# Weighed rows made on VectorE in mid-step, and a batch's closing ReLU and sum moved behind the next batch's tile 1

## The chip, the cores and the metric

One core of one Trainium2 chip runs the kernel. The metric is the device time of one execution in microseconds (us), as the median of several runs. All times of instructions are from one profiled execution of the same kernel.

## The reference

Eight independent batches. Each has 2048 nodes with 64 channels and one dense float32 matrix adj of 2048 x 2048. Two residual layers are computed in turn:

```
h  = relu(layernorm(x))
K  = 0.5 * (adj + adj^T) * sigmoid(U @ U^T)         # layer 0
d  = rsqrt(max(K.sum(-1), 1e-12))
x  = x + w_scale * (K * d[:,None] * d[None,:]) @ h

h  = relu(layernorm(x)) @ W                         # layer 1
e  = a_src . leaky(h)[i] + a_dst . leaky(h)[j]
dj = 0.8 * adj + 0.2 * e
att = softmax over axis 1 (i) of where(dj > 0, dj, -1e12)
x  = x + relu(att @ h)
```

The softmax sums over i, so with j on the partitions it is one row sum for each node j. Dividing by that sum can be done to row j of h in place of column j of att: that row is the "weighed row" of this case.

## The kernel before

**Tiles.** The nodes are 16 tiles of 128. For layer 0, the matrix K of a batch is made in 16 rows of blocks (row r holds the blocks c >= r; the blocks to the left of the diagonal are transposes of blocks made before). For layer 1, tile j is 128 nodes j on the partitions by all 2048 nodes i.

**Layer 0, row r.** SyncE loads a pair of blocks (adj and its transpose) into one of 3 buffers `pair`. VectorE adds the two halves (`make_row`, L456) and multiplies by the gate, with a row sum (L465). TensorE transposes the blocks above the diagonal (`turn_row`, L837), ScalarE copies them to `left` with row sums (`left_row`, L674). VectorE adds up the degree (`degree`, L475 and L478), GpSimd raises it to -0.5 (`invert_degree`, L334) and scales a row of normed x (`scale_row`, L351), and TensorE multiplies the row into `acc0` (`multiply_row`, L859). Row r's transposes stand next to row r-2's product.

**Layer 1, tile j.** SyncE loads tile j of the transposed matrix into one of 4 buffers `adjt`. VectorE makes the logits in two halves with a running minimum (`logits`, L537 and L539) and the shift (`shifts`, L559). ScalarE applies a steep function (`steepen`, L741), then the exponential with its row sum (`exponentials`, L749). VectorE clamps the sum (`total`, L565) and inverts it (`invert`, L570). GpSimd multiplies 128 x 64 of `hidden` by it (`weigh`, L361). TensorE multiplies that weighed row with the tile into `acc1` (`gather_row`, L958), which also sets the buffer of the tile free for tile j+4.

**One step of a batch b** runs over j = 1 to 15, and each engine has its own fixed order, written out by hand. In step j VectorE makes the logits of tile j while ScalarE takes the exponential of tile j-1 and TensorE gathers tile j-2. Beside this, layer 0 of the batches ahead goes on, by two tables:

```python
ROWS_AT = {1: [7, 8], 2: [9], 3: [10, 11], 4: [12], 5: [13, 14], 6: [15], 7: [16, 17]}
NEXT_AT = {10: [1, 2], 11: [3], 12: [4], 13: [5], 14: [6]}
MAKE_NEXT_AT = {8: [0], 9: [1], 10: [2], 11: [3], 12: [4], 13: [5], 14: [6], 15: [7]}
```

Steps 1 to 7 finish rows 7 to 15 of batch b+1 (rows 8 to 15 are made there), and steps 8 to 15 make rows 0 to 7 of batch b+2, turn rows 1 to 6 of it, and carry batch b+1 from layer 0 to layer 1: `residual` (L496, L499) in step 8, the centring, the hidden product, variance, columns and source rows (L894 to L948, L937) in steps 9 to 15. GpSimd also centres, norms (`normalize`, L372 and L375) and, at the end of a step, sums the rows of isolated nodes (`lone`: one product over 128 x 1024, L389, then four halvings, L394) for `gather_lone` (L966).

**The end of a batch.** VectorE makes the logits of tile 0 of batch b+1, clamps and inverts tile 15's sum, makes tile 0's shift, turns the hidden rows of b+1 out of PSUM (`hidden_out`, L522; it waits until the last weighed row and lone's first product have read the old ones), then `finish(b)` (L527: ReLU of `acc1` plus x1, 128 x 1024), then the next step begins with the logits of tile 1. GpSimd's order there is `weigh(14)`, `lone`, `weigh(15)`. TensorE's is source rows, `gather_row(14)`, `hidden_nodes` (L948), `gather_row(15)`, `gather_lone`, and then row 7 of the next step. TensorE's first gather of the next batch waits for `finish(b)`. SyncE stores the output behind that and only then goes on with the loads of the next step.

What sets the order of the work is each engine's own queue, and semaphores between them (`s_e` exponentials made, `s_z` sums inverted, `s_hz` weighed rows made, `s_mm1` tiles gathered, `s_acc1`, `s_out`, `s_lsm` lone sum made).

## Time and profile before

| what | value |
|---|---|
| median of 3 runs | 1109.33 us (1104.61 to 1109.52) |
| profiled execution, its own time | 1118.89 us |
| its span | 1117.1 us |
| granted TensorE clock, mean | 0.901 of full speed |
| TensorE busy | 876.7 us, 78% of the span |
| VectorE busy | 819.6 us, 73% |
| ScalarE busy | 744.9 us, 67% |
| GpSimd busy | 470.2 us, 42% |
| DMA | 290.64 MB, mean 260 GB/s |

The span runs from the first to the last instruction; the execution's own time is 1.8 us more. The profiled execution took 9.6 us (0.9%) longer than the median of the runs without a profile. Busy shares are means over stages with different limits, so no single one of them names the bound. In rows of the trace, PE is TensorE, DVE is VectorE, ACT is ScalarE, POOL is GpSimd. A time in brackets is idle time of the engine just ahead of the instruction, with what ended it.

### The profile page before, as it was taken

The page shows a single profiled execution, that of the slowest core. Times are in us where ns is not written, and L with a number is a line of the kernel's source. Part 1 is how long each engine was busy: PE and PEld are TensorE (multiplying, and loading weights), DVE is VectorE, ACT ScalarE, POOL GpSimd, SP SyncE. Part 2 cuts the span into 40 slices and gives each one's busy share as a digit, 9 for nine tenths or more (in the row PEclk, how much of TensorE's full clock was granted, in tenths as well). Part 3 has the DMA queues.
Part 4 walks back from the last instruction along what each step waited for, and adds up shares of the span by engine and source line. Part 5 has one row for each costly group of instructions (what it writes and reads, how often), then busy time and mean ns, then how long its engine had stood idle before and what let it go on. Part 6 is the DMA issues. An engine that isn't in the chain of part 4 may idle for free.

```text
span 1117.1 us, 13719 instructions
## 1 busy us (share of the span) xinstructions
PE 876.7 (78%) x4304; PEld 410.7 (37%) x4304; DVE 819.6 (73%) x1850; ACT 744.9 (67%) x1090; POOL 470.2 (42%) x469
## 2 busy tenths in 40 slices
PE   7878658977797878977789667977789778987565
PEld 3434523432343333433334323433344324443111
DVE  6744379599686897589676996689775997665664
ACT  5434126857588566957578575866668666888796
POOL 3451245325642554425542465425643354434222
PEclk9989678978999889979889999998889989987779
DMA  8644666778767885869747986778857787546563
GB/s 319 250 144 161 254 235 244 269 278 325 278 230 303 309 333 210 302 261 336 299 165 281 368 305 236 292 267 332 300 197 288 291 325 287 189 153 224 208 237 120
DMA packets 49785, 290.64 MB, mean 260 GB/s; under 512 B 5536, under 2 KB 7712, under 8 KB 23072
## 3 DMA queue, kind: packets, MB, share of 16 engines
q1 hardware_dynamic: 49712, 289.76, 69.6%
q8 instruction: 34, 0.56, 0.2%
q14 instruction: 39, 0.32, 0.1%
HBM read 285.54 MB, written 4.19 MB: 259 GB/s over the span
## 4 chain that ended last, share of the span: by engine, by line
issue 30%; PE 21%; DVE 20%; POOL 17%; DMA 7%; ACT 4%; POOLq 0%; SPq 0%; ACTq 0%; DVEq 0%
PE acc L958 7%; POOL weighed L361 7%; DVE k_rows L456 6%; DVE k_rows L465 5%; DMA pair<-adj_pairs 5%; DVE adjt L537 4%; POOL deg_inv L334 3%; PE acc L859 3%; POOL scaled L351 3%; POOL left L394 2%; PE work L914 2%; PE work L1004 2%; POOL left L389 2%; PE work L837 2%; PE work L904 1%
## 5 line engine op out<-in xcount | busy, mean ns | idle before, releaser
L958 PE MATMUL acc<-adjt,weighed 128*64 128x512 f32 x1024 | 298.6, 706 | 109.0 <-POOL weighed L361 109.0
L674 ACT ACTIVATE left<-work 128x512 f32<-128x512 f32 (+3 forms) x288 | 149.1, 523 | 204.8 <-PE work L837 203.9
L361 POOL TENSOR_SCALAR weighed<-hidden,total_sum 128x64 f32<-128x64 f32 x128 | 148.8, 1163 | 321.6 <-DVE total_sum L570 307.3
L741 ACT ACTIVATE adjt<-adjt,edge 128x2048 f32<-128x2048 f32 x128 | 255.6, 1997 | 41.4 <-DVE low_b L539 41.4
L749 ACT ACTIVATE adjt<-adjt,shift 128x2048 f32<-128x2048 f32 x128 | 256.0, 2000 | 4.3
L334 POOL TENSOR_TENSOR deg_inv<-deg,minus_half 128x1 f32<-128x1 f32 x128 | 114.2, 893 | 273.0 <-DVE deg L478 270.9
L859 PE MATMUL acc<-left,scaled 128*64 128x512 f32 (+3 forms) x576 | 168.8, 556 | 33.6 <-POOL scaled L351 33.6
L837 PE MATMUL work<-cst,k_rows 128*128 128x128 f32 x960 | 150.1, 290 | 55.0 <-DVE deg_part L465 48.9
L859 PE MATMUL acc<-k_rows,scaled 128*64 128x512 f32 (+3 forms) x640 | 188.1, 587 | 3.6 <-POOL scaled L351 3.6
L456 DVE TENSOR_TENSOR k_rows<-pair 128x1024 f32<-128x1024 f32 (+1 forms) x192 | 176.9, 944 | 18.6 <-PE work L837 9.7
L465 DVE CUSTOM_DVE_ANT_0 k_rows<-k_rows,gate 128x1024 f32<-128x1024 f32 (+1 forms) x192 | 185.3, 990 | 2.5 <-ACT gate L793 0.3
L537 DVE CUSTOM_DVE_ANT_0 adjt<-adjt,src_row 128x1024 f32<-128x1024 f32 x128 | 157.0, 1226 | 31.7 <-DMA adjt<-adj_t 15.9
L837 PEld LDWEIGHTS work<-cst,k_rows 128*128 128x128 f32 x960 | 107.5, 146 | 185.5 <-issue 104.9
L958 PEld LDWEIGHTS acc<-adjt,weighed 128*64 128x64 f32 x1024 | 72.6, 153 | 247.2 <-POOL weighed L361 149.4
L539 DVE CUSTOM_DVE_ANT_0 adjt<-adjt,exps 128x1024 f32<-128x1024 f32 x128 | 155.8, 1217 | 0.0
L565 DVE TENSOR_SCALAR total_sum<-total_sum 128x1 f32<-128x1 f32 x128 | 19.1, 150 | 90.3 <-ACT adjt L749 90.2
L859 PEld LDWEIGHTS acc<-k_rows,scaled 128*64 128x64 f32 x640 | 67.8, 151 | 45.6 <-issue 31.6
L351 POOL TENSOR_SCALAR scaled<-x_norm,deg_inv 128x64 f32<-128x64 f32 x128 | 79.0, 617 | 7.9 <-PE acc L859 2.3
L859 PEld LDWEIGHTS acc<-left,scaled 128*64 128x64 f32 x576 | 45.3, 141 | 95.6 <-issue 57.5
L674 ACT ACTIVATION_READ_ACCUMULATOR left<-work 128x1 f32 x288 | 58.0, 202 | 0.0
L475 DVE TENSOR_REDUCE deg<-deg_part 128x1 f32<-128x4 f32 (+3 forms) x128 | 19.4, 151 | 50.9 <-ACT left L674 50.4
L937 PE MATMUL work<-cst,cols 128*128 128x128 f32 x256 | 35.1, 295 | 7.1 <-ACT src_row L731 6.3
(71 smaller groups left out, 723.3 us busy)
## 6 DMA issues: line engine op xcount, KB each, us to landing
adjt<-adj_t SPq DMA_DIRECT2D x128, 1024.0 KB, 5.0
pair<-adj_pairs SPq DMA_DIRECT2D x80, 1024.0 KB, 7.5
pair<-adj_pairs SPq DMA_DIRECT2D x16, 896.0 KB, 6.0
pair<-adj_pairs SPq DMA_DIRECT2D x16, 768.0 KB, 7.0
pair<-adj_pairs SPq DMA_DIRECT2D x16, 640.0 KB, 3.7
pair<-adj_pairs SPq DMA_DIRECT2D x16, 512.0 KB, 3.6
pair<-adj_pairs SPq DMA_DIRECT2D x16, 384.0 KB, 3.6
x_norm<-x_rows SPq DMA_DIRECT2D x8, 512.0 KB, 8.2
```

The costliest lines, as they stand in the source:

```text
L334: nc.gpsimd.tensor_tensor(deg_inv[:, r:r + 1], deg[:, r:r + 1], minus_half[:, :], ALU.pow).then_inc(s_deg, 1)
L361: nc.gpsimd.tensor_scalar(weighed[j % 2][:, :], hidden[:, j * CH:(j + 1) * CH], total_inv[:, j:j + 1], None, ALU.mult).then_inc(s_hz, 1)
L456: nc.vector.tensor_tensor(k_rows[:, at:at + w], p[:, 0:w], p[:, w:2 * w], ALU.add).then_inc(s_sum, 1)
L465: nc.vector.tensor_tensor_reduce(k, k, gate[:, GATE_AT[r] + at:GATE_AT[r] + at + w], 0.5, 0.0, ALU.mult, ALU.add, deg_part[:, col:col + 1] ...
L537: nc.vector.tensor_tensor_reduce(a[:, 0:ROW], a[:, 0:ROW], src_row[:, 0:ROW], -0.8, 3.0e38, ALU.add, ALU.min, low[:, j:j + 1]).then_inc(s_ ...
L539: nc.vector.tensor_tensor_reduce(a[:, ROW:NODES], a[:, ROW:NODES], exps[:, :], -0.8, 3.0e38, ALU.add, ALU.min, low_b[:, j:j + 1]).then_inc ...
L674: nc.scalar.activation(left[:, at:at + w], bank(k)[:, 0:w], ACT.Identity, accum_out=deg_part[:, 6 * r + 2 + g:6 * r + 3 + g]).then_inc(s_d ...
L741: nc.scalar.activation(a, a, ACT.Prelu, bias=edges_of[b % 2][:, j:j + 1], scale=-1.0, alpha=STEEP).then_inc(s_steep, 1)
L749: nc.scalar.activation(a, a, ACT.Exp, bias=shift[:, j:j + 1], accum_out=total_sum[:, j:j + 1]).then_inc(s_e, 1)
L837: t = pe.transpose(bank(k)[:, (c % 4) * P:(c % 4 + 1) * P], k_rows[:, at:at + P], ident)
L859: m = pe.matmul(acc[:, a - lo:z - lo], lw, rhs, start=(r == 0), stop=(r == TILES - 1 and n == len(parts) - 1))
L958: m = pe.matmul(chunk_of(acc1, q), weighed[j % 2][:, :], adjt[j % ADJT_SLOTS][:, q * CHUNK:(q + 1) * CHUNK], start=(j == 0), stop=False)
```

## The change

Five edits:
1. The weighed row moves from GpSimd to VectorE: `weigh` now clamps, inverts and multiplies in one go. GpSimd's three calls are gone.
2. It moves in time. Before, the sum of tile j-1 was clamped at the end of step j. Now clamp, inverse and product stand in mid-step j: behind the first of the step's rows and behind the additions (`sum_row`) of the row being made for b+2, but ahead of that row's gate product (`gate_row`). In steps 8 to 15 that is between L456 and L465.
3. A step's second row (`rows[1:]`), in steps 1, 3, 5, 7 and 10, now stands behind this point, so behind the wait for tile j-1's exponential.
4. `finish(b-1)` moves behind the logits and shift of tile 1 of batch b. The last batch's stays at its end.
5. The store of the output moves on SyncE from the end of a step to the next step's j = 1, behind the load that waits for row 8's sum, and ahead of the loads of j = 2.

```diff
--- before.py
+++ after.py
@@ -286,6 +286,8 @@
                 for j in range(1, TILES):
                     if l0:
                         load_pairs_behind(b + 1, units_of_rows(r for r in ROWS_AT.get(j, []) if UNIT <= r < TILES), not more)
+                    if j == 1 and b > 0:
+                        store(b - 1)
                     if j >= 2:
                         load_adjt_behind(b, j - 2, not l0)
                     if more:
@@ -297,6 +299,8 @@
                 load_adjt_behind(b, TILES - 2, not l0)
                 if l0:
                     load_adjt_behind(b, TILES - 1, False)
+
+            def store(b):
                 sp.wait_ge(s_out, b + 1)
                 sp.dma_start(out[b, :, :], x1[b % 2]).then_inc(s_stored, 16)
 
@@ -321,6 +325,7 @@
                 step(b, True, True)
             step(BATCH - 2, True, False)
             step(BATCH - 1, False, False)
+            store(BATCH - 1)
             sp.wait_ge(s_stored, 16 * BATCH)
 
 
@@ -351,16 +356,6 @@
                 nc.gpsimd.tensor_scalar(scaled[r % 2][:, :], x_norms[b % 2][:, r * CH:(r + 1) * CH],
                                         deg_inv[:, r:r + 1], 0.0, ALU.mult, ALU.max).then_inc(s_scaled, 1)
 
-            def weigh(b, j):
-
-                pool.wait_ge(s_z, TILES * b + j + 1)
-                if j == 0:
-                    pool.wait_ge(s_drained, WORK_AT[b, "nodes"] + 2)
-                if j >= 2:
-                    pool.wait_ge(s_mm1, TILES * b + j - 1)
-                nc.gpsimd.tensor_scalar(weighed[j % 2][:, :], hidden[:, j * CH:(j + 1) * CH],
-                                        total_inv[:, j:j + 1], None, ALU.mult).then_inc(s_hz, 1)
-
             def center(n):
                 pool.wait_ge(s_mean, n + 1)
                 x_norm = x_norms[n % 2]
@@ -397,8 +392,6 @@
 
             def step(b, l0, more):
                 for j in range(1, TILES):
-                    if j >= 2:
-                        weigh(b, j - 2)
                     for n, r in rows_of(b, j):
                         row(n, r)
                     if l0 and j == J_STD:
@@ -407,9 +400,7 @@
                         center(b + 3)
                     if j == TILES - 1 and b + 3 < BATCH:
                         normalize(b + 3)
-                weigh(b, TILES - 2)
                 lone(b)
-                weigh(b, TILES - 1)
 
             nc.gpsimd.memset(minus_half[:, :], -0.5).then_inc(s_const, 1)
             pool.wait_ge(s_const, 2)
@@ -437,7 +428,7 @@
 
         @block.vector
         def _(dve):
-            def make_row(b, r):
+            def sum_row(b, r):
 
                 for n in UNITS_OF[r]:
                     _, c0, c1 = UNITS[n]
@@ -454,6 +445,9 @@
                     at, w = K_AT[r] + (c0 - r) * P, (c1 - c0) * P
                     p = pair[n % PAIR_SLOTS]
                     nc.vector.tensor_tensor(k_rows[:, at:at + w], p[:, 0:w], p[:, w:2 * w], ALU.add).then_inc(s_sum, 1)
+
+            def gate_row(b, r):
+
                 for n in UNITS_OF[r]:
                     _, c0, c1 = UNITS[n]
                     dve.wait_ge(s_sum, len(UNITS) * b + n + 1)
@@ -466,6 +460,10 @@
                                                    0.5, 0.0, ALU.mult, ALU.add,
                                                    deg_part[:, col:col + 1]).then_inc(s_k, 1)
 
+            def make_row(b, r):
+                sum_row(b, r)
+                gate_row(b, r)
+
             def degree(b, r):
 
                 if r >= 1:
@@ -559,15 +557,20 @@
                 nc.vector.tensor_scalar(shift[:, j:j + 1], low[:, j:j + 1], low_b[:, j:j + 1], edges_of[b % 2][:, j:j + 1],
                                         ALU.min, ALU.subtract).then_inc(s_v, 1)
 
-            def total(b, j):
+            def weigh(b, j):
 
                 dve.wait_ge(s_e, TILES * b + j + 1)
                 nc.vector.tensor_scalar(total_sum[:, j:j + 1], total_sum[:, j:j + 1], TINY, None,
                                         ALU.max).then_inc(s_z1, 1)
-
-            def invert(b, j):
                 dve.wait_ge(s_z1, TILES * b + j + 1)
                 nc.vector.reciprocal(total_inv[:, j:j + 1], total_sum[:, j:j + 1]).then_inc(s_z, 1)
+                dve.wait_ge(s_z, TILES * b + j + 1)
+                if j == 0:
+                    dve.wait_ge(s_drained, WORK_AT[b, "nodes"] + 2)
+                if j >= 2:
+                    dve.wait_ge(s_mm1, TILES * b + j - 1)
+                nc.vector.tensor_scalar(weighed[j % 2][:, :], hidden[:, j * CH:(j + 1) * CH],
+                                        total_inv[:, j:j + 1], None, ALU.mult).then_inc(s_hz, 1)
 
             def flags(b):
 
@@ -577,10 +580,10 @@
             def step(b, l0, more):
                 for j in range(1, TILES):
                     rows = rows_of(b, j)
-                    if j >= 2:
-                        invert(b, j - 2)
                     logits(b, j)
                     shifts(b, j)
+                    if j == 1 and b > 0:
+                        finish(b - 1)
                     if l0 and j == J_RESID:
                         residual(b + 1)
                     if l0 and j == J_EDGE:
@@ -588,29 +591,35 @@
                         edges(b + 1)
                     if j == TILES - 1:
                         flags(b)
-                    for n, r in rows:
+                    made = MAKE_NEXT_AT.get(j, []) if more else []
+                    for n, r in rows[:1]:
                         if UNIT <= r < TILES:
                             make_row(n, r)
                         if 1 <= r <= TILES:
                             degree(n, r - 1)
                     if j == J_NEXT and b + 3 < BATCH:
                         mean(b + 3)
-                    if more:
-                        for r in MAKE_NEXT_AT.get(j, []):
-                            make_row(b + 2, r)
+                    for r in made:
+                        sum_row(b + 2, r)
+                    weigh(b, j - 1)
+                    for r in made:
+                        gate_row(b + 2, r)
+                    for n, r in rows[1:]:
+                        if UNIT <= r < TILES:
+                            make_row(n, r)
+                        if 1 <= r <= TILES:
+                            degree(n, r - 1)
                     if j == J_NEXT + 3 and b + 3 < BATCH:
                         variance(b + 3)
-                    total(b, j - 1)
-                invert(b, TILES - 2)
                 if l0:
                     logits(b + 1, 0)
-                total(b, TILES - 1)
-                invert(b, TILES - 1)
+                weigh(b, TILES - 1)
                 if l0:
                     shifts(b + 1, 0)
                 if l0:
                     hidden_out(b + 1)
-                finish(b)
+                else:
+                    finish(b)
 
 
             nc.vector.memset(src_row[:, :], 0.0).then_inc(s_zero, 1)
```

## Rows read from the trace of the kernel before

**Rows 1.** Busy time by stretch: us, engine busy (instructions), PEclk, DMA share, GB/s.

```profile
555.50:610.25 54.75, 50.56 (x288) 25.24 (x290) 38.28 (x100) 42.57 (x77) 21.15 (x27) 0.94 0.66 240
610.25:674.84 64.59, 44.35 (x212) 19.79 (x208) 62.51 (x128) 43.16 (x52) 32.80 (x25) 0.95 0.85 326
```

**Rows 2.** Waits, engine line <- what ended them: us in total, times, longest; whole span.

```profile
PE acc L958 <- POOL weighed L361: 109.0, 68, 5.7
```

**Rows 3.** DVE in order of time, end of two batches: start us, us, instruction [idle before].

```profile
544.74 1.22 DVE L539 CUSTOM_DVE_ANT_0 adjt<-adjt,exps 128x1024 f32<-128x1024 f32 x1
...
673.69 1.22 DVE L539 CUSTOM_DVE_ANT_0 adjt<-adjt,exps 128x1024 f32<-128x1024 f32 x1
...
679.13 1.29 DVE L522 TENSOR_TENSOR hidden<-work,std_inv 128x512 f32<-128x512 f32 x2 [3.73 <-POOL weighed L361]
...
682.80 1.23 DVE L527 SCALAR_TENSOR_TENSOR src_row<-acc,src_row 128x1024 f32<-128x1024 f32 x1 [2.38 <-PE acc L966]
...
686.54 0.15 DVE L475 TENSOR_REDUCE deg<-deg_part 128x1 f32<-128x4 f32 x1
```

**Rows 4.** PE in order of time, the same ends of batches, same columns.

```profile
562.48 1.97 PE L859 MATMUL acc<-left,scaled 128*64 128x512 f32 x4 [3.17 <-POOL scaled L351]
...
669.73 2.02 PE L937 MATMUL work<-cst,cols 128*128 128x128 f32 x16 [1.57 <-ACT src_row L731]
672.77 1.94 PE L958 MATMUL acc<-adjt,weighed 128*64 128x512 f32 x8 [1.02 <-POOL weighed L361]
674.64 2.05 PE L948 MATMUL work<-cst,left 128*128 128x128 f32 x16
679.10 1.94 PE L958 MATMUL acc<-adjt,weighed 128*64 128x512 f32 x8 [2.40 <-POOL weighed L361]
680.87 1.89 PE L966 MATMUL acc<-uniform,left 128*64 128x512 f32 x8
...
689.74 1.07 PE L859 MATMUL acc<-left,scaled 128*64 128x512 f32 x4 [3.17 <-POOL scaled L351]
```

**Rows 5.** POOL in order of time, the same stretch.

```profile
669.15 2.60 POOL L375 TENSOR_TENSOR x_norm<-x_norm,ln_var 128x1024 f32<-128x1024 f32 x1
...
672.68 2.84 POOL L389 TENSOR_TENSOR left<-hidden,flag 128x1024 f32<-128x1024 f32 x1
675.61 3.02 POOL L394 TENSOR_TENSOR left<-left 128x512 f32<-128x512 f32 x4
678.60 0.44 POOL L361 TENSOR_SCALAR weighed<-hidden,total_sum 128x64 f32<-128x64 f32 x1
...
688.58 1.10 POOL L351 TENSOR_SCALAR scaled<-x_norm,deg_inv 128x64 f32<-128x64 f32 x1
```

**Rows 6.** What ended VectorE's idle time ahead of L527, whole span: us, times.

```profile
  PE acc L966: 27.3, 8
```

**Rows 7.** DVE's groups by form: count | busy us, mean ns | idle before.

```profile
L490 DVE TENSOR_SCALAR ln_var<-ln_var 128x16 f32<-128x16 f32 x8 | 1.4, 175 | 0.3
L559 DVE TENSOR_SCALAR shift<-low,low_b,edge 128x1 f32<-128x1 f32 x128 | 34.9, 273 | 4.4
```

**Rows 8.** DVE in order of time: the same gate product alone and beside POOL's L375.

```profile
172.30 0.31 DVE L465 CUSTOM_DVE_ANT_0 k_rows<-k_rows,gate 128x128 f32<-128x128 f32 x1
...
669.92 1.98 DVE L465 CUSTOM_DVE_ANT_0 k_rows<-k_rows,gate 128x128 f32<-128x128 f32 x1
```

**Rows 9.** ACT in order of time, step 14: the exponential of tile 13.

```profile
658.58 2.00 ACT L749 ACTIVATE adjt<-adjt,shift 128x2048 f32<-128x2048 f32 x1
```

**Rows 10.** DVE in order of time, step 14: the sums of row 6.

```profile
660.00 1.55 DVE L456 TENSOR_TENSOR k_rows<-pair 128x1024 f32<-128x1024 f32 x2
```

**Rows 11.** DVE in order of time: the finish of the last two batches.

```profile
1038.96 1.22 DVE L527 SCALAR_TENSOR_TENSOR x<-acc,x 128x1024 f32<-128x1024 f32 x1 [2.38 <-PE acc L966]
...
1112.83 1.22 DVE L527 SCALAR_TENSOR_TENSOR src_row<-acc,src_row 128x1024 f32<-128x1024 f32 x1 [5.58 <-PE acc L966]
```

**Rows 12.** Waits in the last batch, 1039 to 1117 us.

```profile
DVE adjt L537 <- DMA adjt<-adj_t: 7.8, 6, 2.2
```

## The prediction

> **What bounds the kernel now.** I began with the busy time by stretch, because the shares over the whole span (78%, 73%) name no bound. A full batch has three stretches. In steps 1 to 7 TensorE is busy 50.56 of 54.75 us and VectorE only 38.28; in steps 8 to 15 VectorE is busy 62.51 of 64.59 us and TensorE only 44.35 [rows 1]. Between them lies the end of the batch, where nobody is full. The totals of waits come next: TensorE's products stand idle 109.0 us for weighed rows [rows 2], which looks like the prize. It is mostly not, as nearly all of those waits fall where VectorE is the bound and TensorE has time to spare. The place to read is the end of a batch, engine by engine, in order of time.
>
> I count from T, the start of the last logits half of batch b+1's tile 0 (673.69, or 544.74 one batch before) [rows 3], and to the product of row 6, whose start (689.74 or 562.48) opens the stretch in which TensorE never rests [rows 4]. That is 16.05 us in one batch and 17.74 in the other. In between: GpSimd ends `normalize` at 671.75, makes lone's sums until 678.60, and only then the weighed row 15, 0.44 us [rows 5]. TensorE waits 2.40 us for that row, then runs the lone product from 680.87 on. VectorE waits 3.73 us for the same row before `hidden_out`, then 2.38 us for the lone product before `finish`, and only after it comes the degree of row 6 (686.54), from which GpSimd needs until 689.68 for the scaled row on which TensorE has waited 3.17 us [rows 3 to 5]. The eight waits ahead of `finish` sum to 27.3 us [rows 6]; the last is 5.58, four are like this 2.38, and three 4.08. The six full ends (b = 0 to 5) split into three of 17.7 us and three of 16.05.
>
> **The change, part by part: the end of a batch.** TensorE ends its source rows at 671.75, T-1.94 [rows 4]. Tile 14's weighed row is now made in mid-step 15 and long there, so the gather follows at once (1.94), then `hidden_nodes` (2.05), to T+2.0. Tile 15: VectorE clamps at T+1.15 and needs three short instructions, to about T+1.75, so its row is ready and gather 15 runs from T+2.0 to T+3.95. The lone sum must be there by then. GpSimd can start it at 671.75, T-1.94, and its two parts took 2.84 and 3.02 [rows 5], so it ends at T+3.95. Lone product (1.89): T+5.8. From its end at 682.76 TensorE before took until 686.57 (689.74 less the wait of 3.17) for row 7's turns and product and row 8's turns, 3.8 us [rows 4]: it is ready at T+9.6.
>
> VectorE meanwhile: `hidden_out` from T+2.0 to T+3.3 (1.29), logits and shift of tile 1 to T+5.9 (two halves of 1.22 and a short one), `finish` finds its product done and ends at T+7.1 (1.23), degree at T+7.45 [rows 3]. Before, it took 2.8 us from there to the scaled row (686.87 to 689.68), with both GpSimd instructions held up (1.10 for the second) [rows 5]. Now the short instructions of `weigh` stand behind the degree, in which GpSimd's first gets through; I take 2.2 and get T+9.7. **The end shrinks from 16.05 to 9.7, and from 17.74 to 9.7**: 6.35 and 8.04 us, three times each, 43.2 us.
>
> **The weighed row on VectorE.** Clamp and inverse only move. New is one product of 128 x 64 with a pointer scalar for each tile. No row shows it. 16 columns take 175 ns, and an instruction with pointer scalars 273 ns [rows 7]. Tails overlap, so from below it is 0; from above 0.3 us unhindered. I take 0.22, nearest to the first. In steps 1 to 7 VectorE has 16 us of idle time [rows 1] to cover it; without that cover it would cost 1.5 us a batch. In steps 8 to 14 nothing covers it: 7 x 0.22 = 1.5 us a batch.
> The Trainium skill (VectorE: DVE Perf Modes, The TRN2 errata) gives 58 cycles plus one for each pair of columns, by which it would be an estimated 0.09 us, and the six batches would cost 5 us less.
>
> **What GpSimd does in its freed time.** `lone` no longer stands behind weighed row 14. Before, its first product started at 672.68, beside VectorE's L537, and was itself slowed [rows 5]. Now it follows `normalize` directly. A gate product of 0.31 us took 1.98 beside `normalize`, ending just as that ended [rows 8]: it was shut out for 1.67 us. So lone's product may shut VectorE out once more, for up to one such piece. From below this is 0 (GpSimd pays, as before), from above 2 x 1.67 a batch. I take 1.6, one piece. With 1.5 above: 3.1 us x 6 = 18.6 us.
>
> **The moved wait.** The wait for tile j-1's exponential now stands ahead of gate products and of a step's second row. Queued behind it are L465, then TensorE's turns of the next row, then ScalarE's copies, then the next exponential. It costs nothing while the exponential is there when the additions end. The tightest full step is 14: exponential done at 660.58 [rows 9], additions done at 661.55 [rows 10]; clamp and inverse no longer stand ahead of the step (two instructions, some 0.3), so 0.6 us of cover remain. In steps 3 and 5 the second row comes about 0.8 us later; TensorE works off a queue there, so 0. Step 10's second degree is needed one step later, so 0.
>
> **The queues.** On SyncE the store moves behind one load's wait and ahead of the loads of step 2. Its buffer is refilled in step 4, tens of us later: 0. TensorE's gather 0 waits for `finish` at T+7.1 and stands behind row 9's turns, after T+13: 0. On GpSimd three calls go: 0 but for the above.
>
> **The last two batches.** From 6 to 7 VectorE's wait of 2.38 and the 1.22 of `finish` leave the path to tile 1 [rows 11]: 3.6 us. In batch 7 six waits for `adjt` sum to 7.8 us [rows 12]; a tile's buffer comes free when it is gathered, and the weighed row comes up to 1 us earlier, so I take 2 of them. At the very end the last weighed row no longer stands behind lone: of the wait of 5.58 [rows 11], 1.5. Together 7.1.
>
> **The sum:** 43.2 - 18.6 + 7.1 = 31.7 us. The profiled execution, 1118.9, would be 1087; the median lies 9.6 below that, and 1109.3 - 31.7 gives **1077.6, so 1077**.
>
> **Rivals.**
> *More of it is won.* GpSimd's pieces fall into VectorE's gaps (no 1.6) and the product costs 0.1: 43.2 - 4.2 + 7.1 + 2 = 48 less, 1061. For it: L537 has waited for ScalarE's copies there anyway. Against: GpSimd's 128 x 1024 pieces now stand back to back.
> *The pair of ports.* Each VectorE product may itself be shut out by GpSimd, and twice so at lone: 3.3 + 7 x 0.3, and weighed row 15 late by lone's first halving, under half of its 3.02 us, 1.4: 6.8 in place of 3.1 a batch, 22 less gain, 1099. The row for it is the same 1.98 against 0.31 [rows 8]; it concerns an operation with two tensors in, and the new one has one.
> The Trainium skill (SBUF — State Buffer, Who interferes with whom) says that a VectorE `tensor_scalar` from SBUF to SBUF can also use the port pair shared with GpSimd, and that whoever issues first blocks the other for the whole instruction. By that rule this rival has its mechanism; the trace agrees for two inputs only.
> *Slower.* The loop gate product, turns, copies, exponential, weighed row, gate product closes in steps 11 to 14. It decides once the exponential comes later than its cover; with a slow clock in TensorE's gathers ahead of the turns it could be 3 us late. With covers of 1.9, 1.3, 1.4 and 0.6 us (the first three read like that of step 14) that costs 1.1 + 1.7 + 1.6 + 2.4 = 6.8 us a batch, 41 us: 1109.3 - 31.7 + 41 = 1119. Against: weighed rows now come earlier, so gathers do too, and TensorE has 20 us of slack [rows 1].
> *The change doesn't do it.* If the ends are given back to the next wait, tile loads or the copies of ScalarE (42.57 of 54.75 us busy [rows 1]), only the last batches and a little remain: 1105.
>
> **How the numbers follow.** Chances: the forecast 0.60, more 0.10, ports 0.15, given back 0.08, slower 0.07. The range holds the forecast, its bounds, and most of the two cases beside it: 1061 to 1097. A measurement here tells 0.5% from nothing, 5.5 us. Faster by more than that: 0.60 + 0.10 + 0.14 = 0.84, with 1104 as the edge; same 0.09; slower 0.07.
>
> **What would show it.** Right: T to row 6's product near 9.7 us; no VectorE idle time ahead of `hidden_out` over 0.5; `finish` without a wait; weighed rows of 0.2 to 0.3 us on VectorE; the stretch of steps 8 to 15 some 3 us longer; one more stretched VectorE instruction beside lone's product. TensorE's stretch as long as before. Wrong: VectorE idle ahead of L565 in steps 8 to 14, TensorE's rows 9 to 15 with new waits, or the gain at the ends found again as waits on `adjt`.

## The result, and the profile after

| | before | after |
|---|---|---|
| median | 1106.97 us (4 runs, 1100.88 to 1109.52) | 1056.95 us (4 runs, 1055.16 to 1058.67) |
| ratio | | 0.9556, 95% interval 0.9509 to 0.9603 |
| profiled execution, span | 1118.89, 1117.1 us | 1057.69, 1055.6 us |

The change saves 50 us. The forecast was 1077 with a range down to 1061, so the time lies below the range: the direction was right, the size was not. The two profiles differ by 61.5 us of span, as the profiled execution of before was 12 us above its median and that of after is not.

The page of the kernel after: busy time by engine, and the chain that ended last.

```profile
PE 857.1 (81%) x4304; PEld 416.5 (39%) x4304; DVE 855.8 (81%) x1978; ACT 743.9 (70%) x1090; POOL 376.2 (36%) x341
...
PE 35%; DVE 27%; issue 15%; ACT 12%; POOL 8%; DMA 2%; ACTq 0%; POOLq 0%; SPq 0%; DVEq 0%
```

In the kernel before, that chain was 30% issue, 17% POOL and 7% DMA. VectorE now works 36 us more in all (819.6 before), GpSimd 94 us less.

**An end of a batch.** VectorE in order of time, end of batch 3 (start, duration, instruction). T, the start of the second logits half of the next batch's tile 0, is 644.74.

```profile
639.11 1.51 DVE L572 TENSOR_SCALAR weighed<-hidden,total_sum 128x64 f32<-128x64 f32 x1
640.55 1.21 DVE L459 CUSTOM_DVE_ANT_0 k_rows<-k_rows,gate 128x1024 f32<-128x1024 f32 x1
...
641.69 1.98 DVE L459 CUSTOM_DVE_ANT_0 k_rows<-k_rows,gate 128x128 f32<-128x128 f32 x1
...
644.74 1.21 DVE L537 CUSTOM_DVE_ANT_0 adjt<-adjt,exps 128x1024 f32<-128x1024 f32 x1
...
646.26 0.55 DVE L572 TENSOR_SCALAR weighed<-hidden,total_sum 128x64 f32<-128x64 f32 x1
...
646.91 1.28 DVE L520 TENSOR_TENSOR hidden<-work,std_inv 128x512 f32<-128x512 f32 x2
...
650.81 1.23 DVE L525 SCALAR_TENSOR_TENSOR src_row<-acc,src_row 128x1024 f32<-128x1024 f32 x1
...
652.13 0.15 DVE L476 TENSOR_SCALAR deg<-deg 128x1 f32<-128x1 f32 x1
...
652.58 0.25 DVE L572 TENSOR_SCALAR weighed<-hidden,total_sum 128x64 f32<-128x64 f32 x1
```

`hidden_out` (L520) and `finish` (L525) carry no idle time in brackets, where they had 3.73 and 2.38 us [rows 3]. TensorE in the same stretch:

```profile
645.12 2.05 PE L957 MATMUL work<-cst,left 128*128 128x128 f32 x16
647.10 1.94 PE L967 MATMUL acc<-adjt,weighed 128*64 128x512 f32 x8
648.87 1.89 PE L975 MATMUL acc<-uniform,left 128*64 128x512 f32 x8
650.69 0.98 PE L846 MATMUL work<-cst,k_rows 128*128 128x128 f32 x7
...
654.50 1.07 PE L868 MATMUL acc<-left,scaled 128*64 128x512 f32 x4
```

TensorE runs from the gather through the lone product to row 6's product (654.50, T+9.76) without a wait; before, it had two there, 2.40 and 3.17 us [rows 4]. GpSimd there:

```profile
638.66 1.91 POOL L370 TENSOR_TENSOR x_norm<-x_norm,ln_var 128x1024 f32<-128x1024 f32 x1
640.54 2.98 POOL L384 TENSOR_TENSOR left<-hidden,flag 128x1024 f32<-128x1024 f32 x1
643.60 4.11 POOL L389 TENSOR_TENSOR left<-left 128x512 f32<-128x512 f32 x4
```

VectorE's product of tile 14 began 0.45 us after `normalize` (L370) and ended just as that did: 1.51 us in place of 0.25. The small gate product behind it (128x128) took 1.98 us and ended just as the first lone product (L384) did. Both were shut out.

**The stretch of steps 8 to 15** runs from `residual` to T. Here are its six full copies in the kernel before, by engine (us, busy with instructions in the order TensorE, its weight loads, VectorE, ScalarE, GpSimd; then the granted clock, DMA share and GB/s; the second and the fourth stretch and the sum):

```profile
351.82:417.60 65.78, 48.76 (x209) 21.37 (x206) 59.56 (x126) 42.61 (x51) 31.53 (x25) 0.84 0.82 313
...
610.25:673.69 63.44, 43.20 (x208) 19.45 (x205) 61.35 (x124) 42.48 (x51) 31.65 (x25) 0.95 0.85 325
...
sum 387.01, PE 282.67 PEld 124.49 DVE 358.81 ACT 254.36 POOL 184.66; mean PE 47.11 PEld 20.75 DVE 59.80 ACT 42.39 POOL 30.78
```

and the same six after, the first line and the sum:

```profile
221.62:286.29 64.67, 46.43 (x211) 22.17 (x206) 63.44 (x132) 42.75 (x51) 28.81 (x18) 0.89 0.86 333
...
sum 387.82, PE 282.56 PEld 135.23 DVE 378.04 ACT 256.44 POOL 169.87; mean PE 47.09 PEld 22.54 DVE 63.01 ACT 42.74 POOL 28.31
```

This is the main reading. VectorE works 19.2 us more (358.81 to 378.04), and the stretches are only 0.8 us longer. Its idle time fell from 28.2 to 9.8 us.

**The accounts** (us, before to after, from the two traces):

| part | before | after | gain | forecast |
|---|---|---|---|---|
| six ends, T to row 6's product | 99.6 | 57.1 | 42.5 | 43.2 |
| six TensorE stretches, from there to `residual` | 277.2 | 268.5 | 8.7 | 0 |
| six VectorE stretches | 387.0 | 387.8 | -0.8 | -18.6 |
| from the last T to the end | 83.9 | 76.0 | 7.9 | 7.1 for all three |
| batch 6's own stretch to the last T | 45.9 | 44.5 | 1.4 | |
| first T to the first `residual` behind it | 88.9 | 86.4 | 2.5 | |

The sum is 62.2; 0.7 us are lost ahead of the first T, which leaves the 61.5 of the two spans.

### The profile page after: what moved, and what is told of

Its sections match the earlier page's. It is cut to its first block, busy times and chain, and to the rows that moved or that the text cites. A ratio compares the mean times of both kernels' runs of the same rounds, so it can differ in the third digit from the quotient of the medians.

```text
span 1055.6 us, 13719 instructions
## 1 busy us (share of the span) xinstructions
PE 857.1 (81%) x4304; PEld 416.5 (39%) x4304; DVE 855.8 (81%) x1978; ACT 743.9 (70%) x1090; POOL 376.2 (36%) x341
## 4 chain that ended last, share of the span: by engine, by line
PE 35%; DVE 27%; issue 15%; ACT 12%; POOL 8%; DMA 2%; ACTq 0%; POOLq 0%; SPq 0%; DVEq 0%
PE acc L868 12%; PE acc L967 8%; DVE k_rows L459 8%; DVE k_rows L447 8%; PE work L846 7%; ACT adjt L750 6%; DVE adjt L535 5%; ACT adjt L758 3%; ACT left L683 2%; POOL ln_var L367 2%; PE work L1013 2%; POOL scaled L356 2%; PE work L946 2%; PE work L895 1%; POOL deg_inv L339 1%
## 5 line engine op out<-in xcount | busy, mean ns | idle before, releaser
L967 PE MATMUL acc<-adjt,weighed 128*64 128x512 f32 x1024 | 283.7, 675 | 36.9 <-DVE weighed L572 36.8
L339 POOL TENSOR_TENSOR deg_inv<-deg,minus_half 128x1 f32<-128x1 f32 x128 | 130.2, 1017 | 495.7 <-DVE deg L476 493.6
L846 PE MATMUL work<-cst,k_rows 128*128 128x128 f32 x960 | 148.3, 288 | 71.1 <-DVE deg_part L459 65.8
L846 PEld LDWEIGHTS work<-cst,k_rows 128*128 128x128 f32 x960 | 106.5, 145 | 200.8 <-DVE deg_part L459 111.5
L459 DVE CUSTOM_DVE_ANT_0 k_rows<-k_rows,gate 128x1024 f32<-128x1024 f32 (+1 forms) x192 | 182.3, 974 | 2.8 <-ACT gate L802 0.6
L868 PE MATMUL acc<-k_rows,scaled 128*64 128x512 f32 (+3 forms) x640 | 180.7, 569 | 3.6 <-POOL scaled L356 3.6
L868 PE MATMUL acc<-left,scaled 128*64 128x512 f32 (+3 forms) x576 | 163.7, 544 | 14.1 <-POOL scaled L356 13.8
L535 DVE CUSTOM_DVE_ANT_0 adjt<-adjt,src_row 128x1024 f32<-128x1024 f32 x128 | 157.5, 1231 | 17.5 <-ACT exps L740 10.3
L967 PEld LDWEIGHTS acc<-adjt,weighed 128*64 128x64 f32 x1024 | 72.1, 149 | 167.4 <-issue 101.3
L356 POOL TENSOR_SCALAR scaled<-x_norm,deg_inv 128x64 f32<-128x64 f32 x128 | 106.5, 832 | 13.3 <-PE acc L868 2.3
L868 PEld LDWEIGHTS acc<-k_rows,scaled 128*64 128x64 f32 x640 | 65.1, 144 | 42.0 <-issue 27.5
L563 DVE TENSOR_SCALAR total_sum<-total_sum 128x1 f32<-128x1 f32 x128 | 19.1, 150 | 75.3 <-ACT adjt L758 75.3
L946 PE MATMUL work<-cst,cols 128*128 128x128 f32 x256 | 41.6, 330 | 25.0 <-ACT src_row L740 24.3
L384 POOL TENSOR_TENSOR left<-hidden,flag 128x1024 f32<-128x1024 f32 x8 | 21.5, 2689 | 91.3 <-DVE flag L578 91.3
L946 PEld LDWEIGHTS work<-cst,cols 128*128 128x128 f32 x256 | 38.4, 237 | 37.5 <-issue 36.8
```

The source lines that it names most:

```text
L339: nc.gpsimd.tensor_tensor(deg_inv[:, r:r + 1], deg[:, r:r + 1], minus_half[:, :], ALU.pow).then_inc(s_deg, 1)
L356: nc.gpsimd.tensor_scalar(scaled[r % 2][:, :], x_norms[b % 2][:, r * CH:(r + 1) * CH], deg_inv[:, r:r + 1], 0.0, ALU.mult, ALU.max).then_i ...
L459: nc.vector.tensor_tensor_reduce(k, k, gate[:, GATE_AT[r] + at:GATE_AT[r] + at + w], 0.5, 0.0, ALU.mult, ALU.add, deg_part[:, col:col + 1] ...
L535: nc.vector.tensor_tensor_reduce(a[:, 0:ROW], a[:, 0:ROW], src_row[:, 0:ROW], -0.8, 3.0e38, ALU.add, ALU.min, low[:, j:j + 1]).then_inc(s_ ...
L846: t = pe.transpose(bank(k)[:, (c % 4) * P:(c % 4 + 1) * P], k_rows[:, at:at + P], ident)
L868: m = pe.matmul(acc[:, a - lo:z - lo], lw, rhs, start=(r == 0), stop=(r == TILES - 1 and n == len(parts) - 1))
```

## Experiments

Each ratio is to the kernel before as it ran beside that run (medians of 1106.6 to 1111.9 us), with its 95% interval. Where two kernels are compared in us, the medians are meant, and the changed kernel's is 1056.95. "Stretches" are the six VectorE stretches and "ends" the six ends.

**e1_end_only**: the kernel before with edits 4 and 5 alone.

```diff
                     shifts(b, j)
+                    if j == 1 and b > 0:
+                        finish(b - 1)
...
-                finish(b)
+                else:
+                    finish(b)
```

> The kernel before, with only finish and the store moved behind the next batch's tile 1; weighed rows stay on GpSimd. The theory of parts: VectorE still waits for weighed row 15 ahead of hidden_out (T+5.4), but no longer for the lone product; from T (start of the second logits half of tile 0) to row 6's product 13.6 us in place of 16.05 or 17.7; about 18 us less over six batches and 3 in the last two: 1087 us. Steps 8 to 15 keep their waits (step 10 for ScalarE's copies, some for pair loads). The rival, that moving finish is the whole change: 1060 or less.

Measured: 1088.12 us, 0.9843 [0.9756, 0.9929]. The ends sum to 82.6 us, the stretches to 386.8 with 24.8 us of idle time. So `finish` alone is worth some 17 us, nearly all of it at the ends, and it leaves the stretches as they were.

**e2_rows_only**: the changed kernel without edits 4 and 5.

```diff
                     shifts(b, j)
-                    if j == 1 and b > 0:
-                        finish(b - 1)
...
                     hidden_out(b + 1)
-                else:
-                    finish(b)
+                finish(b)
```

> The changed kernel with finish and the store put back to the end of the batch. The theory of parts: hidden_out without a wait, then finish waits for the lone product until T+6, tile 1's logits after it; T to row 6's product about 12.4 us; 6 x 2.7 and some 3 in the last batches more than the changed kernel's 1057: 1077 us. Steps 8 to 15 as in the changed kernel (no wait in step 10). The rival, that the weighed rows give nothing by themselves: 1100.

Measured: 1083.62 us, 0.9792 [0.9731, 0.9853]. The ends sum to 71.1 us. The stretches are 388.7 us with 379.7 busy and 9.1 idle, as in the changed kernel. The time is 6.6 us over what was expected. TensorE's stretches, which the expectation left as they were, took 274.8 us, 6.3 more than in the changed kernel: four of the six ran at a granted clock of 0.96 to 0.97. The two halves of the change are worth about 1.6% and 2.1% alone and 4.4% together. That the idle time went belongs to the weighed rows.

**e3_gpsimd_mid**: the changed kernel, with the product back on GpSimd. In GpSimd's order it now stands in step j behind the scaling of the step's first row, and tile 15's stands behind `lone`; the code shows only the product itself.

```diff
-                nc.vector.tensor_scalar(weighed[j % 2][:, :], hidden[:, j * CH:(j + 1) * CH],
+                nc.gpsimd.tensor_scalar(weighed[j % 2][:, :], hidden[:, j * CH:(j + 1) * CH],
                                         total_inv[:, j:j + 1], None, ALU.mult).then_inc(s_hz, 1)
...
```

> The changed kernel, but the product of 128 x 64 stays on GpSimd: clamp and inverse in mid-step on VectorE, GpSimd's product behind them, weighed row 15 behind lone. Tells the time of the weighed row from its engine. If it is the time: steps 8 to 15 have no wait in step 10 or for pair loads, and save the product on VectorE (6 x 1.5) and perhaps its shut-outs; the end is 13.6 us as row 15 stands behind lone, 24 more: 1057 + 24 - 12 = 1069. If it is the engine: the waits are all back, 1087 or more.

Measured: 1121.84 us, 1.0156 [1.0083, 1.0228], slower than before, and far from what was expected. Where VectorE was idle, over the whole span (us in total, times, longest):

```profile
DVE total_sum L578 <- ACT adjt L766: 117.8, 56, 5.6
...
DVE adjt L550 <- issue: 19.0, 6, 3.5
```

The clamp waited 75.3 us for the exponentials in the changed kernel and waits 117.8 here; in the six stretches it was 0.9 and is 26.7. The stretches take 405.6 us with 352.6 busy. The early place of the clamp did not pay with the product at this place on GpSimd; another place in GpSimd's order was not tried.

**e4_vector_late**: the changed kernel, with `weigh` at the end of a step and rows made in one go, as before.

```diff
-                    for r in made:
-                        sum_row(b + 2, r)
-                    weigh(b, j - 1)
-                    for r in made:
-                        gate_row(b + 2, r)
+                    for r in made:
+                        make_row(b + 2, r)
...
+                    weigh(b, j - 1)
```

> The changed kernel with clamp, inverse and product on VectorE, but at the end of the step and with a step's rows together as before. If the waits in steps 8 to 15 (18 us in the trace of before: 9.5 in step 10, 8.5 for pair loads) went because the rows are ready in mid-step, they come back here: 1075. If the engine alone did it: 1057. The end of a batch stays at 9.7 us for both.

Measured: 1084.05 us, 0.98 [0.9736, 0.9864]. This is 9 us above the case in which the waits come back and 27 above the changed kernel, and the waits did not come back: both sides of the expectation missed. Some 15 of the 27 us lie at the ends, which sum to 71.9 us (10.3 to 13.7 each) where 9.7 was expected of each, and 8 in the stretches. There the products were clean (13.1 us for the 48 of them, against 25.8 in the changed kernel), but the additions rose from 92.4 to 100.8 us and the gate products from 100.4 to 106.5: GpSimd shut out other operations in their stead, in five of the stretches also the small one that makes the flags (L578), 9.3 us for six where it took 1.0. The stretches are 396.0 us, 386.3 of them busy. So which instruction meets GpSimd matters by 8 us.

**e6_pairs_first**: the kernel before, SyncE's pair loads ahead of its tile load in steps 8 to 14. **e7_degree_later**: the kernel before, step 10's second degree behind row 2's making. Each goes at one of the two largest waits of the stretches before, 8.5 us for pairs and 9.5 for ScalarE's copies.

```diff
+                    if more:
+                        load_pairs_behind(b + 2, units_of_rows(MAKE_NEXT_AT.get(j, [])), False)
                     if j >= 2:
                         load_adjt_behind(b, j - 2, not l0)
-                    if more:
-                        load_pairs_behind(b + 2, units_of_rows(MAKE_NEXT_AT.get(j, [])), False)
```

> The kernel before, with SyncE's pair loads of a step ahead of its tile load. If the 8.5 us of VectorE's waits for pair loads came from the tile load's wait for its gather at the head of SyncE's queue, they go and nothing else changes: 1107 - 8 = 1099. If the loads are limited by bandwidth: 1107. Slower if tiles now come late (their load stands behind a wait for the additions).

```diff
                         for r in MAKE_NEXT_AT.get(j, []):
                             make_row(b + 2, r)
+                    for n, r in late:
+                        degree(n, r - 1)
```

> The kernel before, with step 10's second degree (row 1) behind the making of row 2, as the change has it. If the wait of up to 2.5 us in step 10 goes because the degree stands later: 1107 - 9 = 1098. If it goes because gathers are earlier, the wait only moves to the clamp at the end of the step (tile 9's exponential is as late): 1107.

Measured: 1107.38 us, 0.9977 [0.9953, 1.0001], and 1113.4 us, 1.001 [0.9975, 1.0044]. In e6 the wait for pairs went and that for the copies rose to 11.6 us; in e7 the wait for the copies went and that for pairs rose to 14.5. **e9_both_orders** makes both edits.

> The kernel before, with SyncE's pair loads ahead of its tile load in steps 8 to 14, and step 10's second degree behind row 2's making, both together. Each alone only put one kind of wait in the place of the other (idle time of VectorE in its six stretches 28.2 before, 18.6 and 18.5). Theory, that the waits have one common cause behind them, late gathers of TensorE, which wait for GpSimd's weighed rows: a wait on adjt or on the exponentials takes their place, idle at 12 to 19 us, time 1100 to 1107. Rival, that they are two separate causes, each hidden behind the other: both go, idle under 6 us, time 1090 to 1096.

Measured: 1105.61 us, 0.9985 [0.9958, 1.0011]. Both waits went; waits for tile loads (5.9 us), exponentials (3.9) and the clamp (2.3) took their place. The stretches are 379.6 us with 361.6 busy. So the two waits were not two separate causes, and no single wait was the limit; that late gathers stand behind both, as the theory had it, this run does not show. (The expectation sets 28.2 us, all idle time, beside 18.6 and 18.5, idle time with a named cause; that was 22.4 before, and all idle time is 24.4 in e6 and 24.2 in e7.)

**e8_lone_later**: the changed kernel, `lone` held until the logits of the next batch's tile 0 begin.

```diff
                 pool.wait_ge(s_flag, b + 1)
+                if b < BATCH - 1:
+                    pool.wait_ge(s_begun, TILES * (b + 1) + 1)
```

> The changed kernel, with GpSimd's lone held until VectorE has begun the logits of the next batch's tile 0. Takes away one overlap of a 128 x 1024 GpSimd product with a gate product: the 128-column gate product of step 15 falls from 1.98 to 0.3 us, step 15 from 9.0 to about 7.9. The lone sum comes 0.6 us too late for the lone product. Net 0 to 1 us a batch better: 1052 to 1057. Rival: the sum becomes the bound of the end, 6 x 1 worse: 1063.

Measured: 1071.37 us, 0.9646 [0.9605, 0.9688]. The ends sum to 70.0 us, 11.6 each, so a later lone sum is paid for there, more than either side expected. The stretches fell to 381.5 us, with 365.8 busy: without lone beside it VectorE had 12 us less to do. Half of its idle time there, 8.0 of 15.7 us, now lies at one place, ahead of the logits of the next batch's tile 0. They start when ScalarE has made the last of the source rows, and so they do in all six (the first, ScalarE and then VectorE):

```profile
282.04 0.58 ACT L742 ACTIVATE exps<-work 128x512 f32<-128x512 f32 x1 [1.04 <-PE work L948]
...
282.79 1.23 DVE L537 CUSTOM_DVE_ANT_0 adjt<-adjt,src_row 128x1024 f32<-128x1024 f32 x1 [2.26 <-issue]
```

**e10_inverse_early**: the kernel before, the inverse right behind the clamp, product still on GpSimd.

```diff
-                    if j >= 2:
-                        invert(b, j - 2)
...
                     total(b, j - 1)
+                    invert(b, j - 1)
```

> The kernel before, with the inverse of tile j-1's sum made right behind its clamp, at the end of step j, not at the start of step j+1; GpSimd still makes the product. The weighed row can come some 0.2 to 0.5 us earlier, mostly held up by GpSimd's start beside VectorE's logits. Theory, that what counts is that VectorE itself makes the row ahead of its logits, out of reach of a shut-out GpSimd: little changes, idle in the stretches 18 to 28 us, TensorE still waits over 80 us in all for weighed rows, time 1100 to 1107. Rival, that the early inverse is enough: GpSimd gets its product in ahead of the logits, TensorE's waits for weighed rows fall below 60 us and the idle time below 10 us, time 1085 to 1092.

Measured: 1105.9 us, 0.9997 [0.9963, 1.003], as the theory had it. TensorE still waited 114.2 us for GpSimd's rows. The time hardly moved; the earlier inverse is not what the change lives on.

**e11_product_twice**: the changed kernel, with every weighed row multiplied twice.

```diff
+                nc.vector.tensor_scalar(weighed[j % 2][:, :], hidden[:, j * CH:(j + 1) * CH],
+                                        total_inv[:, j:j + 1], None, ALU.mult).then_inc(s_twice, 1)
+                dve.wait_ge(s_twice, TILES * b + j + 1)
                 nc.vector.tensor_scalar(weighed[j % 2][:, :], hidden[:, j * CH:(j + 1) * CH],
                                         total_inv[:, j:j + 1], None, ALU.mult).then_inc(s_hz, 1)
```

> The changed kernel, with each weighed row multiplied twice into the same place, the second behind the first. It prices one product of 128 x 64 on VectorE. Theory, that VectorE sets the time of steps 8 to 14: 7 or 8 products a batch of 0.25 to 0.3 us, over six batches, and half as much in the last two, 12 to 18 us more than the changed kernel: 1069 to 1075, with VectorE's stretches (387.8 us) near 401. Rival, that the idle time that is left (9.8 us in the stretches) still takes most of it: under 5 us more, below 1062.

Measured: 1079.61 us, 0.9766 [0.972, 0.9811], 22.7 us over the changed kernel. The stretches grew from 387.8 to 403.1 us: 15.3 us for 48 products, a mean of 0.32, all of it in line, and 7 more elsewhere, which puts the time 4.6 us over the theory's end. Five of the 48 were themselves shut out for up to 1.82 us, and gate products got shorter for it; one that met nothing added 0.29 us from start to start. In the changed kernel VectorE does set these stretches.

**e13_lone_first_finish_late**: the changed kernel, `lone` ahead of `normalize`, and `finish` behind the degree of row 6.

```diff
+                lone(b)
                 if l0 and b + 3 < BATCH:
                     normalize(b + 3)
-                lone(b)
```

> The changed kernel, with GpSimd's sum of isolated nodes ahead of its normalize, and VectorE's finish behind the degree of row 6. The run with the lone sum held back showed the ends longer by its delay, so the sum sets the end. Theory, that GpSimd's lone sum, then finish ahead of the degree, set the 9.5 us of an end: lone comes 2 to 3 us earlier, the degree 1.2 us earlier, ends near 8 us, six times 1.2 to 1.5 us less: 1048 to 1050. Rival, that the shut-outs of VectorE by GpSimd are only moved (normalize then runs beside the logits and hidden_out of the end): same time as the changed kernel, 1055 to 1059.

Measured: 1057.64 us, 0.9568 [0.9524, 0.9612], the same as the changed kernel. Its TensorE in order of time at one end (T is 525.17):

```profile
519.83 3.20 PE L946 MATMUL work<-cst,cols 128*128 128x128 f32 x16 [4.42 <-ACT src_row L740]
522.96 2.36 PE L967 MATMUL acc<-adjt,weighed 128*64 128x512 f32 x8
525.25 2.05 PE L957 MATMUL work<-cst,left 128*128 128x128 f32 x16
527.23 1.94 PE L967 MATMUL acc<-adjt,weighed 128*64 128x512 f32 x8
529.00 1.89 PE L975 MATMUL acc<-uniform,left 128*64 128x512 f32 x8
```

The time is the rival's, though not by its reason alone. From 519.83 on TensorE never waits. With the sum ready early, TensorE's own work, begun behind ScalarE's `src_row`, sets the end.

**e14_gather_late** and **e15_gather_later**: the changed kernel, with TensorE's gathers in steps 8 to 15 held until the first or the second half of the step's logits is made.

```diff
                 pe.wait_ge(s_hz, TILES * b + j + 1)
+                if 6 <= j < TILES - 2:
+                    pe.wait_ge(s_ta, TILES * b + j + 3)
```

(In e15 the semaphore is `s_t`.)

> The changed kernel, with TensorE's gathers in steps 8 to 15 held until the first half of the step's logits is made, about 1.3 us into the step, near where they began before (1.59 us into a step, held up by GpSimd's weighed row); in the changed kernel they begin 0.7 to 0.9 us into steps 12 to 14. VectorE and GpSimd are left as they are. Theory, that late gathers hold up TensorE's turns and products behind them, the tile buffers and ScalarE's copies, and that the 18 us of waits that went came from that: idle time of VectorE in its six stretches rises from 2 us with a named cause to 8 to 18, time 1063 to 1075. Rival, that the waits went for another reason, such as GpSimd's queue or the order on VectorE: idle as in the changed kernel, 1055 to 1060.

> As the run before it, but held until the second half of the step's logits is made, about 2.5 us into the step, later than in the kernel before. Theory: waits of 20 to 45 us in the stretches, time 1075 to 1100. Rival: TensorE has 20 us of slack in a stretch and takes the delay out of it, 1055 to 1062.

Measured: 1058.93 us, 0.9591 [0.9504, 0.9677], and 1081.41 us, 0.9776 [0.9709, 0.9844]. Gathers that begin 1.4 us into steps 12 to 14, where the kernel before had them at 1.6 and the changed one at 0.7 to 0.9, cost nothing: stretches 388.9 us. At 2.5 us the stretches take 402.8, with 24.7 us of idle time. The wait of VectorE for pairs in e15, from 220 to 900 us (in total, times, longest):

```profile
DVE k_rows L447 <- DMA pair<-adj_pairs: 11.7, 10, 2.2
```

That wait was 0.3 us in the changed kernel; the clamp's wait for exponentials in the stretches rose from 0.9 to 5.6. The rival held in e14, the theory in e15. So gathers at 1.4 us cost nothing, and a limit that runs through the gathers and SyncE's loads lies close behind. It does not clear late gathers of the waits of before: in steps 10 and 11 the kernel before began them 4.0 and 2.6 us in on the mean, e14 only 2.7 and 1.7, and e15 4.8 and 3.1.

**e16_less_sum_after** and **e17_less_sum_before**: either kernel, with the last quarter of the columns of each addition left out in steps 8 to 15. These columns keep older values, so the output is no longer the reference's; the two runs tell of times alone.

```diff
+                    v = 3 * w // 4 if b >= 2 and r < 8 else w
-                    nc.vector.tensor_tensor(k_rows[:, at:at + w], p[:, 0:w], p[:, w:2 * w], ALU.add)
+                    nc.vector.tensor_tensor(k_rows[:, at:at + v], p[:, 0:v], p[:, w:w + v], ALU.add)
```

> The changed kernel, but in steps 8 to 15 each addition of a pair of blocks makes only the first three quarters of its columns; the rest keep older values. It takes some 21 us of VectorE's time out of the six stretches (additions 92.4 us there) and nothing else. Theory, a second limit: in both kernels something besides VectorE needs 378 to 387 us for the six stretches, and the 18 us of waits of the kernel before were the room between it and VectorE's work, which the products then filled: the stretches stay at 376 or above, waits come back at 10 us or more, time 1045 to 1057. Rival, the change took the waits away: the stretches fall from 388 to 366 to 370, time 1035 to 1040.

> The kernel before, with the same quarter of the additions left out in steps 8 to 15. Theory of the second limit: its stretches (387 us, 358.8 of them VectorE's work) lose little, under 8 us, and their idle time rises from 28 us to 41 or more, time within 8 us of the kernel before. Rival, that its waits are fixed delays that lie in line with VectorE's work, not beside it: they stay at 28 us of idle time and the stretches fall to 366 to 370, time 18 to 21 us under the kernel before.

Measured: 1048.12 us, 0.9439 [0.9409, 0.9468], and 1101.09 us, 0.9911 [0.9863, 0.9958]. The six stretches of e16:

```profile
219.82:282.96 63.14, 47.60 (x217) 22.63 (x213) 61.69 (x134) 43.19 (x52) 28.40 (x19) 0.89 0.90 342
...
sum 379.41, PE 290.14 PEld 138.68 DVE 362.56 ACT 256.96 POOL 160.47; mean PE 48.36 PEld 23.11 DVE 60.43 ACT 42.83 POOL 26.75
```

VectorE lost 15.5 us of work (378.04 to 362.56), the stretches 8.4; idle time rose from 9.8 to 16.8, and waits for pairs, all but absent in the changed kernel (0.3 us), were back (VectorE's waits of e16, from 220 to 900 us):

```profile
DVE k_rows L448 <- DMA pair<-adj_pairs: 4.0, 6, 1.7
```

In e17 it lost 10.3 us of work (other operations were stretched more than before), and the stretches went from 387.0 to 385.0. Both stood nearer to the second limit than to their rivals (366 to 370), but in e16 over half of the work taken out did shorten the stretches. In e17 the rebound of idle time (36.4 us for 41) was smaller than written, and the time 1.5 us further below the kernel before than the 8 allowed.

All stretches in one table, in order of VectorE's busy time:

| kernel | busy | length | idle |
|---|---|---|---|
| e17 | 348.6 | 385.0 | 36.4 |
| e3 | 352.6 | 405.6 | 53.0 |
| before | 358.8 | 387.0 | 28.2 |
| e7 | 359.4 | 383.6 | 24.2 |
| e6 | 361.4 | 385.8 | 24.4 |
| e9 | 361.6 | 379.6 | 18.0 |
| e10 | 361.7 | 382.7 | 21.0 |
| e1 | 362.0 | 386.8 | 24.8 |
| e16 | 362.6 | 379.4 | 16.8 |
| e8 | 365.8 | 381.5 | 15.7 |
| e13 | 377.4 | 387.2 | 9.8 |
| after | 378.0 | 387.8 | 9.8 |
| e14 | 378.1 | 388.9 | 10.8 |
| e15 | 378.2 | 402.8 | 24.7 |
| e2 | 379.7 | 388.7 | 9.1 |
| e4 | 386.3 | 396.0 | 9.7 |
| e11 | 394.0 | 403.1 | 9.1 |

From 377 us of work up, the six stretches are the work plus 9 to 11 us (e15 apart, whose gathers are held back). Below 366 they stay between 379 and 387 whatever the work (e3 apart, whose exponentials come late). The step from one to the other lies near 370, an estimate from this table, in which no kernel stands between 366 and 377.

## Why the prediction missed

**The end of a batch was right.** Its sum gave T+9.7, and 9.22 to 9.90 was measured; the six ends gave 42.5 us for 43.2. `hidden_out` and `finish` wait for nothing, and e8 shows that the lone sum stands close behind. TensorE's granted clock entered here too: over the ends of 17.7 us it was 0.88 to 0.91 (from T-2 on), with 13.1 us of work, over those of 16.05 it was 1.00 with 11.5. So the two kinds of end that the prediction counted separately were one, at two clocks. That the total came so near is in part luck: the six ends before were 17.72, 16.05, 17.74, 16.05, 17.98 and 14.07 us, 99.6 in all, and not three of 17.7 and three of 16.05, 101.3. The last is short because GpSimd has no `normalize` in it. Six ends of 9.7 would have given 41.4 us; the new ones took 9.5 on the mean.

**VectorE's price was right as a total, from parts that were not.** 3.1 us a batch was forecast, 1.5 for seven products and 1.6 for one shut-out; the busy time rose by 3.2. A stretch holds eight products, and an unhindered one took 0.25 us where 0.22 was taken. The estimate of 0.09 us from the Trainium skill (VectorE: DVE Perf Modes, The TRN2 errata) fell short: the measured 0.25 decides. The 48 products of the stretches took 25.8 us, 13.1 when clean, so 12.7 were shut-outs; gate products and additions got 3.9 shorter. That is 2.2 us a batch for the products and 1.5 for shut-outs; the 0.5 beyond 3.2 is overlap with neighbours (the product at 652.58 ends at 652.83, and the next instruction starts at 652.75). Of eight products in the stretch that ends at 644.74, two took 1.51 us, the one in step 12 and that of step 15; the others took 0.25 to 0.31. The ports rival was thus right in its mechanism: an operation with one tensor in is shut out too. The Trainium skill says so (SBUF — State Buffer, Who interferes with whom), and here the trace agrees, 0.25 to 1.51. Its price was wrong: 1099 assumed twice the cost.

**The step that failed is "In steps 8 to 14 nothing covers it."** The prediction took VectorE's added work there as added time, 18.6 us; 0.8 came. In the kernel before the six stretches held 28.2 us of idle time, 22.4 of it with a cause in brackets: 9.5 for ScalarE's copies (step 10), 8.5 for pairs, 4.4 for exponentials. The added work took the place of these. e16 and e17 show that they were in the main room beside a second limit, and not delays in line: with 10.3 us less of VectorE's work the stretches of before got only 2.1 shorter and 8.2 came back as idle time; with 15.5 less those of after got 8.4 shorter, to 379.4, and 7.0 came back. e6, e7 and e9 show that no one wait is that limit, as each gives way to another. It was not seen because the prediction read the stretch that ends at 673.69. There VectorE is busy for 61.35 of 63.44 us, the fullest of the six; in that of 351.82 it is 59.56 of 65.78, and the sum over all six is one line of the view by stretch. What the second limit is made of stays open. Two parts can be seen: e15 brings up waits for pairs when the gathers are late, and e8, with less work, waits for the source rows at the stretch's end (8.0 us; the 4.4 us for exponentials of before lie at the same place, ahead of tile 0's logits). That the weighed rows' earlier gathers lowered it is possible (379.4 in e16 against 385.0 in e17), but e9 had 379.6 with gathers near those of before, so it was not shown. TensorE's clock is a rival that no run sets apart: the three stretches of before at a granted clock of 0.84 held 5.0 to 6.2 us of idle time and took 65.6 to 66.0 us, the one at 0.95 held 2.1 and took 63.44; the last, at 0.89, does not fit, with 6.0 us in 61.58.

**TensorE's stretches, forecast unchanged, gained 8.7 us.** Three of the six took 45.07 us before, at a granted clock of 1.00; the other three 46.65 to 47.77, at 0.94 to 0.96. After, all six ran at 1.00, five in 44.68 and one in 45.10. So 6.8 us are clock. One stretch of each kind:

```profile
562.48:610.25 47.77, 46.76 (x263) 22.89 (x265) 31.52 (x86) 38.26 (x68) 18.46 (x25) 0.94 0.68 247
...
654.50:699.18 44.68, 43.90 (x264) 21.89 (x265) 33.53 (x94) 41.08 (x73) 13.97 (x18) 1.00 0.78 280
```

The runs show more than that. In all ten traces of kernels with edits 4 and 5 (the changed one, e1, e3, e4, e8, e11, e13 to e16) the six stretches ran at 1.00; in each of the seven without them (before, e2, e6, e7, e9, e10, e17) one to five of the six ran at 0.94 to 0.97, and the six took 271.8 to 280.2 us. So the clock goes with the moved `finish` and store, not with the weighed rows, and not with the length of the ends: those of e2 sum to 71.1 us, those of e1 to 82.6. In e3 five of the ends themselves (from T-2 on) ran at 0.81 and in e4 three at 0.78 to 0.84, and the stretches behind them still at 1.00. None of this was in the prediction. How the moved `finish` does it was not tried, and how much of the 8.7 us belongs to this one execution of before stays open.

**The last batches** gave 11.8 us where 7.1 was forecast. Of this 2.5 lie in a stretch that the prediction did not count, from the first T to the first `residual`.

From the forecast's 31.7 us: 17.8 more in VectorE's stretches, 8.7 more in TensorE's, 4.7 more in the last batches and the first, 0.7 less at the ends and 0.7 lost at the start give the 61.5 of the two traces. Of these, 11.5 lie in the profiled execution of before and not between the medians.

**The other rivals.** "More of it is won" (1061) came nearest in time, but for other reasons: the shut-outs it excluded did come. The slower loop did not close: the wait for exponentials ahead of L563 is 0.9 us over the six stretches. It is a real risk, though: e3, with the product one engine further, ran into it at 1.0156 of before. Nothing was given back at the ends.

## What to carry to other kernels

Before pricing work added to the busiest engine, sum its idle time over all copies of the stretch, not over one, and ask of each wait whether it lies in line or beside: added work can cost far less than its length while there is room beside a second limit (here 0.8 us for 19.2), and in full once the room is gone (e11). A wait that changes its name when it is removed is the sign of a second limit behind; a run that takes work out of the engine shows how far off it is. Here a small operation between two engines was best on the one whose queue already stood at that point (1057 us, against 1122 in e3), though it cost that engine time.

## What was not expected of the hardware

A 128 x 64 `tensor_scalar` of VectorE took 0.25 us alone and 1.51 beside a 128 x 1024 `tensor_tensor` of GpSimd (L370 in step 15, L362 in step 12), ending together with it. In e4 a `tensor_scalar` of 128 x 16 took 1.83 us where it took 0.175 on the mean of eight in the changed kernel. Taking such a victim away did not save its time: in e4 the weighed rows of the six stretches took 12.7 us less, and the additions and gate products 14.5 more and the flags 8.3 more. And TensorE's stretches ran at a granted clock of 1.00 in every kernel in which `finish` stood behind the next batch's tile 1 or later, and in part at 0.94 to 0.97 in every other.
